# One load for the square weights, x on ScalarE's queue, the rotation table in two pieces, and zeros multiplied on TensorE ahead of the first weights

## Chip, cores and metric

The kernel runs on all 8 cores of one Trainium2 chip, the same program on each with its own two sequences of the batch; no core talks to another. The metric is the device time of the slowest core, in microseconds (us). Engines are named as in the profile: PE is TensorE (PEld its weight loads), DVE VectorE, ACT ScalarE, POOL GpSimd, SP SyncE; SPq is SP while it issues a DMA.

## What is computed

A retention layer with a rotary scheme, then a mixture-of-experts layer, each normed and added to its input. The reference, cut to what matters here (16 sequences of 256 tokens, 128 channels, 16 heads of 8):

```python
Q = jnp.einsum('bsd,hud->bshu', ln(x), WQ)      # K and V the same way
Q = xpos_rotate(Q); K = xpos_rotate(K)          # pairs turned by cos/sin of the position
QK = jnp.einsum('bihd,bjhd->bhij', Q, K) * decay_mask(s, scale)
R = group_norm(jnp.einsum('bhij,bjhd->bihd', QK, V), gamma, beta)
x = x + ln(R @ WO)
x = x + ln(ffn(ln(x)))     # ffn: router, top 2 of 16 experts, silu(gate)*up, down, shared expert
```

## The kernel before

Each core holds two sequences, called batches b = 0 and 1. A batch is two tiles r = 0, 1 of 128 tokens in the partitions; `x[b]` is 128 x 512: two tiles by token, then the same two by channel (transposed on the host), so that TensorE can use them without a transposition.

All inputs are loaded at the start by one queue, SP's, in the order in which `load` is called at lines 393 to 406. Each load is one `dma_start` of 128 rows and has its own semaphore `ld_...`, which the first user waits for: `w_in` (the weights of Q and K and the centring matrix, 192 KB), `x[0]` by token and by channel (128 KB each, `ld_x0` and `ld_xt0`), `wv_in` (64 KB), `rot` (the rotation table, 512 KB), `mask`, `ident`, `x[1]` (256 KB, `ld_x1`), `d_in` (640 KB, `ld_downs`), the gates, the ups and small ones.

The order of each engine's work is written out by hand in the table `STAGES`, one list per engine; an engine works through its list strictly in order, and each stage waits for the semaphores of its inputs. At the start:

- TensorE: `centre_wqk` multiplies the Q and K weights by the centring matrix (line 425, waits for `ld_qk`), `centre_wv` does it for V (line 429, waits for `ld_wv`), `project_qk.0.0` and `.0.1` (line 437) and `project_v.0.0`, `.0.1` (line 447) project the first batch, then the same for the second, once x[1] is there, then `prefix` (line 457). `warm` (line 421) multiplies zeros; before the change it stands only further down in the list. A matmul of 4-byte numbers is two records in the trace, so "x2" is one matmul.
- ScalarE: loads its table, `take_wqk` (line 589) copies the centred weights out of PSUM, `take_v` (line 601), `row_means.0` (line 608, waits for `ld_downs`), then `take_qk.1.0` and `.1.1` (line 594), which scale the second batch's projections.
- VectorE: `x_stats.0`, `x_aggr.0` (lines 735, 741), `wv_head_sums` and `centre_wv_heads` (lines 752, 756: the rest of V's centring), `rotate.0.0`, `rotate.0.1` (lines 767, 769: wait for `ld_rot`), `rotate_sum.0.0` (line 774), `x_stats.1` (waits for `ld_x1`), `rotate_sum.0.1`, `x_aggr.1`, and further down `rotate_whole.1` (lines 782, 783) and `apply` (line 794).
- GpSimd: fills `zeros` (line 969), `x_rstd.0` (lines 985, 987), `outer_pool.0.0.0` (line 724, waits for the rotated keys and for v), `x_rstd.1`, which waits for `x_aggr.1`, and so on.

Of the kernel before, what the change touches and what calls it, by code (L numbers as in the profile page):

```python
# [26 lines left out]
P = 128  # L27
# [23 lines left out]
def constants():  # L51

    pos = np.arange(S, dtype=np.float32)
    expo = np.arange(0, DH, 2, dtype=np.float32) / np.float32(DH)
    angle = (np.float32(10.0) ** (np.float32(-4.0) * expo)).astype(np.float32)
    turn = (pos[:, None] * angle[None, :]).astype(np.float32).astype(np.float64)
    cos, sin = np.cos(turn), np.sin(turn)
    scale = (1.0 - 2.0 ** (-5.0 - np.arange(H))).astype(np.float64)


    grow = scale[None, :] ** (np.arange(S)[:, None] - S // 2)
    c = np.zeros((S, 2, H, DH))
    s = np.zeros((S, 2, H, DH))
    for n, w in enumerate((grow, 1.0 / grow)):
        c[:, n, :, 0::2] = cos[:, None, :] * w[:, :, None]
        c[:, n, :, 1::2] = cos[:, None, :] * w[:, :, None]
        s[:, n, :, 0::2] = -sin[:, None, :] * w[:, :, None]
        s[:, n, :, 1::2] = sin[:, None, :] * w[:, :, None]
    c = c.reshape(P, R * 2 * D)
    s = s.reshape(P, R * 2 * D)  # L70
    before = np.triu(np.ones((P, P)), 1)
    count = np.broadcast_to(np.arange(E), (P, E))
    rotation = np.concatenate([c, s], axis=1).astype(np.float32)
    masks = np.concatenate([before, count], axis=1).astype(np.float32)
# [15 lines left out]
    pe="""  # L90
        centre_wqk centre_wv project_qk.0.0 project_qk.0.1 project_v.0.0 project_v.0.1 project_qk.1.0
        project_qk.1.1 project_v.1.0 project_v.1.1 prefix.0.0.0 prefix.0.0.1 prefix.0.1.0 prefix.0.1.1 warm.1
# [14 lines left out]
    act="""  # L107
        sqrt_table.0 take_wqk take_v.0.0 take_v.0.1 row_means.0 take_qk.1.0 take_qk.1.1 centre_rows.0 take_v.1.0
        take_v.1.1 row_means.1 row_means.2 centre_rows.1 up_high.0 head_square.0.0 head_square.0.1 up_high.1
# [42 lines left out]

def build(nc, qk_w, wv_w, ident_in, x_in, rotation, masks, gates, ups, downs, affine, router_bias, sel_in, out):
    fp32 = mybir.dt.float32
# [6 lines left out]
    with ExitStack() as ctx:  # L161
        def sb(name, shape, dt=fp32):
            return ctx.enter_context(nc.sbuf_tensor(name, shape, dt))
# [4 lines left out]
        def pb(name):  # L168
            return ctx.enter_context(nc.psum_tensor(name, [P, 512], fp32))


        w_in = sb("w_in", [P, 3 * D])
        wqk_in, centre = w_in[:, 0:2 * D], w_in[:, 2 * D:]
        wv_in = sb("wv_in", [P, D])
        ident = sb("ident", [P, P])
        rot = sb("rot", [P, 2, R, 2 * D])
        mask = sb("mask", [P, P + E])
# [111 lines left out]
                "high_act", "high_dve", "qk_sb", "rot_ab", "rot_whole", "qk_done", "qk_whole")  # L289
        LOADS = ("qk", "x0", "xt0", "wv", "rot", "mask", "ident", "x1", "downs", "gates", "ups", "affine", "rbias", "sel")  # L290
        sems = {k: ctx.enter_context(nc.semaphore(k)) for k in list(PER) + list(ONCE) + [f"ld_{k}" for k in LOADS]}

# [95 lines left out]
        @block.sync  # L388
        def _(sp):
            def load(name, dst, src):  # L390
                sp.dma_start(dst, src).then_inc(sems[f"ld_{name}"], 16)

            load("qk", w_in[:, :], qk_w)
            load("x0", x[0][:, 0:R, :], x_in[0, :, 0:R, :])
            load("xt0", x[0][:, R:, :], x_in[0, :, R:, :])
            load("wv", wv_in[:, :], wv_w)
            load("rot", rot[:, :, :, :], rotation.rearrange("p (c r n) -> p c r n", c=2, r=R))
            load("mask", mask[:, :], masks)
            load("ident", ident[:, :], ident_in)
# [12 lines left out]
        @block.tensor
        def _(pe):
            mm = nc.tensor.matmul

            def warm(later):
# [4 lines left out]
                mm(bank_c[:, 0:P], zeros[:, 0:P], zeros[:, 0:P], start=True, stop=True)  # L421

            def centre_wqk():
                pe.wait_ge(sems["ld_qk"], 16)
                mm(bank_a[:, 0:2 * D], centre, wqk_in, start=True, stop=True).then_inc(sems["wqk_ps"], 1)

            def centre_wv():
                pe.wait_ge(sems["ld_wv"], 16)
                mm(bank_s0[:, 0:D], centre, wv_in[:, :], start=True, stop=True).then_inc(sems["wv_ps"], 1)

            def project_qk(b, r):
                if b == 0 and r == 0:
                    pe.wait_ge(sems["wqk_sb"], 1)
                    pe.wait_ge(sems["ld_xt0"], 16)
                if b == 1 and r == 0:
                    pe.wait_ge(sems["ld_x1"], 16)
                mm(bank_qk[b][r][:, 0:2 * D], x[b][:, R + r, :], wqk[:, :], start=True,
                   stop=True).then_inc(sems["qk_ps"], 1)

            def project_v(b, r):  # L440
                if b == 0 and r == 0:
                    pe.wait_ge(sems["wv_done"], 1)
                    pe.wait_ge(sems["ld_xt0"], 16)
                if b == 1 and r == 0:
# [109 lines left out]
            def down(b, n, r):  # L554
# [19 lines left out]
        def _(act):  # L574
            Copy, Identity, Square = ACT.Copy, ACT.Identity, ACT.Square
            activate = nc.scalar.activation


            def sqrt_table(n):
# [128 lines left out]
            def var_y2(b, r):  # L708
                for t in range(R):
                    if t == r or bank_out[b][t] is bank_out[b][r]:  # L710
                        act.wait_ge(sems[f"down_ps{t}"], upto(f"down_ps{t}", b))
                variance(y2_v[b], r, y2_sq[b], bank_out[b][r][:, tile(r)], root_eps[:, :]).then_inc(sems["y2_var"], 1)

            run(dict(sqrt_table=sqrt_table, silu_table=silu_table, take_wqk=take_wqk, take_qk=take_qk, take_v=take_v, head_root=head_root,
                     y_root=y_root, ln2_root=ln2_root, y2_root=y2_root, row_means=row_means, centre_rows=centre_rows,
# [13 lines left out]
        def _(dve):  # L729
# [30 lines left out]
            def rotate(b, r):  # L760

                if b == 0 and r == 0:
                    dve.wait_ge(sems["ld_rot"], 16)
                dve.wait_ge(sems["x_rstd"], upto("x_rstd", b))
                dve.wait_ge(sems["qk_ps"], upto("qk_ps", b, r + 1))
                both, scale = bank_qk[b][r][:, 0:2 * D], ln1_r[b][:, r:r + 1]
                nc.vector.scalar_tensor_tensor(heads(rot_b[b][:, r, :], 2), heads(both, 2)[:, :, ::-1], scale,
                                               heads(rot[:, 1, r, :], 2), ALU.mult, ALU.mult)
                nc.vector.scalar_tensor_tensor(rot_a[b][:, r, :], both, scale, rot[:, 0, r, :], ALU.mult, ALU.mult
                                               ).then_inc(sems["rot_ab"], 1)  # L770
# [5 lines left out]
            def rotate_whole(b):  # L776

                dve.wait_ge(sems["qk_sb"], R)
                dve.wait_ge(sems["ld_rot"], 16)
                flat = lambda a: a.rearrange("p r n -> p (r n)")  # L780
                both = flat(qk_in[b][:, :, :])
                tt(heads(flat(rot_b[b][:, :, :]), 2), heads(both, 2)[:, :, ::-1], heads(flat(rot[:, 1, :, :]), 2), ALU.mult)
                tt(flat(rot_a[b][:, :, :]), both, flat(rot[:, 0, :, :]), ALU.mult).then_inc(sems["rot_whole"], 1)

# [338 lines left out]
```

## Time and profile before

| | |
|---|---|
| time, median of 3 runs | 67.12 us (66.98 to 67.16) |
| the profiled execution's own time | 67.12 us |
| its span on the slowest core (core 4) | 65.3 us |
| spans of the eight cores | 64.1 to 65.3 us |
| busy, core 4: PE, DVE, ACT, POOL | 51.4, 41.9, 38.6, 38.3 us |
| DMA | 3.77 MB, all loads on one queue; DMA work up to about 16.5 us |

The span counts from the first to the last instruction; 1.8 us of the time lie around it. A row of the timeline gives the start (us from the span's start), the length, the engine, line and operation, output and inputs, and in brackets how long the engine was idle before it and what ended that. The chain of waits is followed back from the last instruction. The windows give each engine's busy time in a stretch, then the granted TensorE clock, the mean busy share of the 16 DMA engines and the GB/s moved.

### The profile page before, as it was taken

The page shows a single profiled execution, that of the slowest core. Times are in us where ns is not written, and L with a number is a line of the kernel's source. Part 1 is how long each engine was busy: PE and PEld are TensorE (multiplying, and loading weights), DVE is VectorE, ACT ScalarE, POOL GpSimd, SP SyncE. Part 2 cuts the span into 40 slices and gives each one's busy share as a digit, 9 for nine tenths or more (in the row PEclk, how much of TensorE's full clock was granted, in tenths as well). Part 3 has the DMA queues.
Part 4 walks back from the last instruction along what each step waited for, and adds up shares of the span by engine and source line. Part 5 has one row for each costly group of instructions (what it writes and reads, how often), then busy time and mean ns, then how long its engine had stood idle before and what let it go on. Part 6 is the DMA issues. An engine that isn't in the chain of part 4 may idle for free.

```text
span 65.3 us, 1196 instructions; the slowest of 8 cores (64.1 to 65.3 us)
## 1 busy us (share of the span) xinstructions
PE 51.4 (79%) x332; PEld 43.3 (66%) x332; DVE 41.9 (64%) x122; ACT 38.6 (59%) x131; POOL 38.3 (59%) x62
## 2 busy tenths in 40 slices
PE   0070597995999960999959999999999999999800
PEld 0030585841586320569938999998999999999700
DVE  0031079997999999958999894688373024356350
ACT  5310003189993269416839689995655866959620
POOL 6605001699999994499170023599537977898000
PEclk9999999999999999558999999999999999999995
DMA  0619999994000000000000000000000000000102
GB/s 0 201 28 178 315 306 298 306 334 135 2 0 0 0 0 0 0 5 0 15 0 0 0 0 0 0 0 0 5 10 0 0 0 0 0 0 10 66 14 80
DMA packets 2214, 3.77 MB, mean 58 GB/s; under 512 B 512, under 2 KB 1536, under 8 KB 2208
## 3 DMA queue, kind: packets, MB, share of 16 engines
q1 hardware_dynamic: 2208, 3.70, 19.4%
q8 instruction: 3, 0.05, 0.3%
q14 instruction: 3, 0.02, 0.1%
HBM read 3.43 MB, written 0.26 MB: 57 GB/s over the span
## 4 chain that ended last, share of the span: by engine, by line
PE 48%; DVE 25%; DMA 8%; issue 7%; ACT 4%; POOL 2%; SPq 2%; DVEq 0%; ACTq 0%; POOLq 0%
DMA wv_in<-in_wv 8%; PE bank_a L565 6%; PE bank_s L565 5%; DVE qs L794 3%; PE bank_u L497 3%; PE bank_u L499 3%; PE bank_u L498 3%; PE bank_c L552 3%; DVE ret_f L822 3%; DVE ret L801 3%; ACT y_sq L667 3%; PE bank_s L457 3%; DVE qk L774 2%; DVE dp L808 2%; POOL ln_r L987 2%
## 5 line engine op out<-in xcount | busy, mean ns | idle before, releaser
L724 POOL TENSOR_TENSOR kv<-qk,v 128x512 f32<-128x512 f32 x6 | 6.7, 1140 | 5.0 <-ACT v L601 5.0
L457 PE MATMUL bank_s<-kv,mask 128*128 128x512 f32 x16 | 8.9, 673 | 0.8 <-POOL kv L724 0.8
L700 ACT ACTIVATE cbc<-bank_c 128x256 f32<-128x256 f32 x16 | 6.1, 383 | 4.0 <-PE bank_c L552 3.9
L945 DVE TENSOR_TENSOR hid<-bank_u,part 128x256 f32<-128x256 f32 x8 | 3.4, 424 | 7.1 <-PE bank_a L565 4.1
L1073 POOL TENSOR_TENSOR part<-sil,cbc 128x256 f32<-128x256 f32 x8 | 5.8, 730 | 1.2 <-ACT cbc L700 1.1
L1073 POOL TENSOR_TENSOR hid<-part,cbc 128x256 f32<-128x256 f32 x8 | 5.8, 732 | 0.8 <-ACT cbc L700 0.6
L565 PE MATMUL bank_a<-d_centred,hid 128*128 128x128 f32 x36 | 6.2, 274 | 0.0
L497 PE MATMUL bank_u<-xm_hi,w_up 128*128 128x256 f32 x18 | 5.8, 323 | 0.0
L457 PEld LDWEIGHTS bank_s<-kv,mask 128*128 128x128 f32 x16 | 2.8, 207 | 4.2 <-POOL kv L724 2.3
L552 PE MATMUL bank_c<-comb_t,sel 128*128 128x256 f32 x16 | 5.3, 330 | 0.0
L565 PE MATMUL bank_s<-d_centred,hid 128*128 128x128 f32 x36 | 5.3, 274 | 0.0
L794 DVE TENSOR_TENSOR qs<-bank_s,qk 128x1024 f32<-128x1024 f32 x4 | 4.8, 1214 | 0.7 <-PE bank_s L457 0.7
L565 PEld LDWEIGHTS bank_a<-d_centred,hid 128*128 128x128 f32 x36 | 5.2, 191 | 0.0
L421 PEld LDWEIGHTS bank_c<-zeros 128*128 128x128 f32 x36 | 4.5, 192 | 1.0 <-issue 1.0
L499 PE MATMUL bank_u<-xm_lo,w_up 128*128 128x256 f32 x18 | 5.1, 282 | 0.0
L498 PE MATMUL bank_u<-xm_hi,w_up 128*128 128x256 f32 x18 | 5.1, 282 | 0.0
L421 PE MATMUL bank_c<-zeros 128*128 128x128 f32 x36 | 4.7, 277 | 0.0
L565 PEld LDWEIGHTS bank_s<-d_centred,hid 128*128 128x128 f32 x36 | 4.7, 191 | 0.0
L601 ACT ACTIVATE v<-bank_y,ln_r 128x128 f32<-128x128 f32 x4 | 1.2, 363 | 5.7 <-PE bank_y L447 5.7
L1045 POOL TENSOR_TENSOR hot_p<-hot,prob 128x64 f32<-128x64 f32 x2 | 0.6, 293 | 6.0 <-ACT prob L690 4.8
L801 DVE TENSOR_REDUCE ret<-qs 128x128 f32<-128x1024 f32 x2 | 4.0, 2021 | 0.0
L945 DVE TENSOR_TENSOR part<-bank_u,sil 128x256 f32<-128x256 f32 x8 | 3.1, 418 | 1.4 <-PE bank_u L499 1.4
(173 smaller groups left out, 163.9 us busy)
## 6 DMA issues: line engine op xcount, KB each, us to landing
d_in<-in_downs SPq DMA_DIRECT2D x1, 640.0 KB, 8.3
g_in<-in_gates SPq DMA_DIRECT2D x1, 584.0 KB, 9.7
u_in<-in_ups SPq DMA_DIRECT2D x1, 576.0 KB, 11.1
rot<-in_rotation SPq DMA_DIRECT2D x1, 512.0 KB, 6.3
x<-in_x SPq DMA_DIRECT2D x2, 128.0 KB, 4.1
x<-in_x SPq DMA_DIRECT2D x1, 256.0 KB, 6.9
result<-x SPq DMA_DIRECT2D x2, 128.0 KB, 1.7
w_in<-in_qk SPq DMA_DIRECT2D x1, 192.0 KB, 2.6
```

Of the source, the lines that this page charges most:

```text
L421: mm(bank_c[:, 0:P], zeros[:, 0:P], zeros[:, 0:P], start=True, stop=True)
L457: m = mm(bank_state[h][:, :], before, kv[b][r][h][:, :], start=(r == 0), stop=(r == R - 1))
L497: mm(dst, low[:, cols], xm_hi[b][:, :], start=True, stop=False)
L498: mm(dst, high[:, cols], xm_hi[b][:, :], start=False, stop=False)
L499: return mm(dst, high[:, cols], xm_lo[b][:, :], start=False, stop=True)
L552: mm(bank_c[:, 0:N], sel[:, tile(j)], comb_t[b][:, :], start=True, stop=True).then_inc(sems["c_ps"], 1)
L565: mm(bank_out[b][r][:, tile(r)], hid[n][:, tile(r)], w_down[:, tile(n)], start=(n == 0 and (alone or r == 0)), stop=(n == UNITS - 1 and (a ...
L700: activate(cbc[j][:, :], bank_c[:, 0:N], Copy).then_inc(sems["cbc_done"], 1)
L724: return engine.tensor_tensor(kv[b][r][h][:, :].rearrange("p (h u v) -> p h u v", u=DH, v=DH), k.unsqueeze(3).broadcast_to([P, HH, DH, DH] ...
L794: tt(qs[b][h][:, :, :].rearrange("p r (n v) -> p r n v", v=DH), heads(bank_state[h][:, :]).unsqueeze(1).broadcast_to([P, R, HH * DH, DH]), ...
L945: tt(dst[:, :], bank_up[(b * UNITS + n) % 2][:, 0:N], other[:, :], ALU.mult).then_inc(up_used(b, n)[0], 1)
L1073: tt(dst[:, :], other[:, :], cbc[n - 1][:, :], ALU.mult).then_inc(weight_used(b, n)[0], 1)
```

## The change

The input tensor of V's weights is appended to that of Q, K and the centring matrix: one load of 256 KB (`w_in`, 128 x 512) in place of 192 and 64 KB. x[0] comes in one load of 256 KB, issued by ScalarE as its first instruction (`load_x.0`), in place of two of 128 KB from SP. The rotation table is laid out by tile and loaded in two pieces of 256 KB, `ld_rot0` and `ld_rot1`; `rotate.0.r` waits for its piece, `rotate_whole.1` for both. On TensorE, four `warm.0`, four matmuls of 32 rows each into four banks (`warm_rows`) and four of 32 columns each (`warm_columns`), all of zeros, stand ahead of `centre_wqk`; `centre_wv` moves behind the two `project_qk`. The lists of VectorE and GpSimd are as they were, and what is computed is the same.

```diff
@@ STAGES
-        centre_wqk centre_wv project_qk.0.0 project_qk.0.1 project_v.0.0 project_v.0.1 project_qk.1.0
+        warm.0 warm.0 warm.0 warm.0 warm_rows warm_columns
+        centre_wqk project_qk.0.0 project_qk.0.1 centre_wv project_v.0.0 project_v.0.1 project_qk.1.0
...
-        sqrt_table.0 take_wqk take_v.0.0 take_v.0.1 row_means.0 take_qk.1.0 take_qk.1.1 centre_rows.0 take_v.1.0
+        load_x.0 sqrt_table.0 take_wqk take_v.0.0 take_v.0.1 row_means.0 take_qk.1.0 take_qk.1.1 centre_rows.0 take_v.1.0
@@ sync
             load("qk", w_in[:, :], qk_w)
-            load("x0", x[0][:, 0:R, :], x_in[0, :, 0:R, :])
-            load("xt0", x[0][:, R:, :], x_in[0, :, R:, :])
-            load("wv", wv_in[:, :], wv_w)
-            load("rot", rot[:, :, :, :], rotation.rearrange("p (c r n) -> p c r n", c=2, r=R))
+            for r in range(R):
+                load(f"rot{r}", rot[:, r, :, :], rotation.rearrange("p (r c n) -> p r c n", c=2, r=R)[:, r, :, :])
@@ tensor
+            def warm_rows():
+                pe.wait_ge(sems["zero_ready"], 1)
+                for g, bank in enumerate((bank_u0, bank_u1, bank_g, bank_c)):
+                    rows = slice(32 * g, 32 * g + 32)
+                    mm(bank[:, 0:P], zeros[rows, 0:P], zeros[rows, 0:P], start=True, stop=True)
+
+            def warm_columns():
+                pe.wait_ge(sems["zero_ready"], 1)
+                for g in range(4):
+                    mm(bank_c[32 * g:32 * g + 32, 0:P], zeros[:, 0:32], zeros[:, 0:P], start=True, stop=True)
...
             def centre_wv():
-                pe.wait_ge(sems["ld_wv"], 16)
-                mm(bank_s0[:, 0:D], centre, wv_in[:, :], start=True, stop=True).then_inc(sems["wv_ps"], 1)
+                pe.wait_ge(sems["ld_qk"], 16)
+                mm(bank_s0[:, 0:D], centre, wv_in, start=True, stop=True).then_inc(sems["wv_ps"], 1)
@@ scalar
+            def load_x(b):
+                act.dma_start(x[b][:, :, :], x_in[b]).then_inc(sems[f"ld_x{b}"], 16)
@@ vector, rotate
-                if b == 0 and r == 0:
-                    dve.wait_ge(sems["ld_rot"], 16)
+                if b == 0:
+                    dve.wait_ge(sems[f"ld_rot{r}"], 16)
```

TensorE's list from its start; before, `centre_wv` (bank_s) stands second and no zeros are multiplied:

```order
L425 MATMUL bank_a<-w_in 128x256 [waits ld_qk]
L429 MATMUL bank_s<-wv_in,w_in 128x128 [waits ld_wv]
L437 MATMUL bank_u<-wqk,x 128x256 [waits ld_xt0,wqk_sb]
L437 MATMUL bank_u<-wqk,x 128x256
L447 MATMUL bank_y<-wv,x 128x128 [waits ld_xt0,wv_done]
L447 MATMUL bank_y<-wv,x 128x128
L437 MATMUL bank_g<-wqk,x 128x256 [waits ld_x1]
```

The same place in the changed kernel:

```order
L419 MATMUL bank_c<-zeros 128x128 [waits zero_ready] x4
L425 MATMUL bank_u<-zeros 128x128 [waits zero_ready]
L425 MATMUL bank_u<-zeros 128x128
L425 MATMUL bank_g<-zeros 128x128
L425 MATMUL bank_c<-zeros 128x128
L430 MATMUL bank_c<-zeros 32x128 [waits zero_ready]
L430 MATMUL bank_c<-zeros 32x128 x3
L434 MATMUL bank_a<-w_in 128x256 [waits ld_qk]
L446 MATMUL bank_u<-wqk,x 128x256 [waits ld_x0,wqk_sb]
L446 MATMUL bank_u<-wqk,x 128x256
L438 MATMUL bank_s<-w_in 128x128 [waits ld_qk]
L456 MATMUL bank_y<-wv,x 128x128 [waits ld_x0,wv_done]
```

Twelve matmuls of zeros have come ahead of the first one of weights, and V's centring now stands behind both projections of Q and K. VectorE's list at that place is unchanged, with the reduction of `bank_s` ahead of the first rotation; in the changed kernel it reads:

```order
L747 BN_STATS x_st<-x 128x6 [waits ld_x0]
L753 BN_AGGR x_mv<-x_st 128x2 [waits x_st]
L764 TENSOR_REDUCE wv_sum<-bank_s 128x16 [waits wv_ps]
L768 SCALAR_TENSOR_TENSOR wv<-wv_sum,bank_s 128x128 [waits wv_sum_done]
L779 SCALAR_TENSOR_TENSOR rot_b<-bank_u,ln_r,rot 128x256 [waits qk_ps,x_rstd,ld_rot0]
```

What moved is what `wv_ps` stands for: it comes two projections later than in the list before.

SP's list of loads before, then in the changed kernel:

```order
L391 DMA w_in<-in_qk 128x384
L391 DMA x<-in_x 128x256 x2
L391 DMA wv_in<-in_wv 128x128
L391 DMA rot<-in_rotation 128x1024
L391 DMA mask<-in_masks 128x144
L391 DMA ident<-in_ident 128x128
L391 DMA x<-in_x 128x512
L391 DMA d_in<-in_downs 128x1280
```

```order
L391 DMA w_in<-in_qk 128x512
L391 DMA rot<-in_rotation 128x512 x2
L391 DMA mask<-in_masks 128x144
L391 DMA ident<-in_ident 128x128
L391 DMA x<-in_x 128x512
L391 DMA d_in<-in_downs 128x1280
```

SP issues two loads fewer ahead of x[1]; the x of the first batch has gone to ScalarE.

## Rows read from the trace of the kernel before

**Rows 1.** The page: span, and GB/s moved in 40 equal slices.
```profile
span 65.3 us, 1196 instructions; the slowest of 8 cores (64.1 to 65.3 us)
...
GB/s 0 201 28 178 315 306 298 306 334 135 2 0 0 0 0 0 0 5 0 15 0 0 0 0 0 0 0 0 5 10 0 0 0 0 0 0 10 66 14 80
```

**Rows 2.** The cores: span and mean granted TensorE clock.
```profile
core 3: 64.1 us, clock 0.990
core 4: 65.3 us, clock 0.963
```

**Rows 3.** The chain of waits, core 4: start, length, what.
```profile
2.12 5.04 DMA wv_in<-in_wv
7.20 0.80 PE bank_s L429 x2
8.00 0.87 PE bank_u L437 x2
...
34.96 1.18 PE bank_c L421 x10
```

**Rows 4.** Timeline of core 4, 0 to 9.5 us.
```profile
0.74 0.31 POOL L969 MEMSET zeros<- 128x256 f32 x1 [0.29 <-POOLq L1116]
0.74 0.38 SPq L391 DMA_DIRECT2D w_in<-in_qk  x1
...
1.18 0.90 SPq L391 DMA_DIRECT2D x<-in_x  x2
...
3.35 1.22 PE L425 MATMUL bank_a<-w_in 128*128 128x256 f32 x2 [3.35 <-DMA w_in<-in_qk]
...
4.31 0.49 DVE L735 BATCH_NORM_STATS2 x_st<-x 128x6 f32<-128x128 f32 x2 [4.31 <-DMA x<-in_x]
...
4.61 0.38 ACT L589 ACTIVATE wqk<-bank_a 128x256 f32<-128x256 f32 x1 [2.38 <-PE bank_a L425]
...
7.20 0.80 PE L429 MATMUL bank_s<-wv_in,w_in 128*128 128x128 f32 x2 [2.63 <-DMA wv_in<-in_wv]
...
8.03 0.29 DVE L752 TENSOR_REDUCE wv_sum<-bank_s 128x16 f32<-128x128 f32 x1 [2.96 <-PE bank_s L429]
8.36 0.29 DVE L756 SCALAR_TENSOR_TENSOR wv<-wv_sum,bank_s 128x128 f32<-128x128 f32 x1
9.01 0.48 DVE L767 SCALAR_TENSOR_TENSOR rot_b<-bank_u,ln_r,rot 128x256 f32<-128x256 f32 x1 [0.36 <-DMA rot<-in_rotation]
```

**Rows 5.** Timeline of core 4, 10.5 to 15.5 us.
```profile
10.60 0.41 DVE L774 TENSOR_TENSOR qk<-rot_a,rot_b 128x256 f32<-128x256 f32 x1
...
10.94 0.47 DVE L735 BATCH_NORM_STATS2 x_st<-x 128x6 f32<-128x128 f32 x2
...
11.33 1.19 DVE L774 TENSOR_TENSOR qk<-rot_a,rot_b 128x256 f32<-128x256 f32 x1
...
12.76 0.28 POOL L985 TENSOR_TENSOR ln_e<-x_mv,eps_t 128x2 f32<-128x2 f32 x1 [0.52 <-DVE x_mv L741]
12.84 0.31 ACT L608 ACTIVATE row_scrap<-d_in 128x128 f32<-128x128 f32 x1 [1.55 <-DMA d_in<-in_downs]
...
14.38 0.47 ACT L594 ACTIVATE qk_in<-bank_g,ln_r 128x256 f32<-128x256 f32 x1 [0.27 <-POOL ln_r L987]
...
15.25 1.07 DVE L782 TENSOR_TENSOR rot_b<-qk_in,rot 128x512 f32<-128x512 f32 x1 [0.40 <-ACT qk_in L594]
```

**Rows 6.** Windows of core 4; the last two columns: DMA share, GB/s.
```profile
2.50:3.00 0.50, 0.00 (x0) 0.00 (x0) 0.00 (x0) 0.00 (x0) 0.16 (x1) 1.00 1.00 354
3.50:4.00 0.50, 0.50 (x2) 0.35 (x2) 0.00 (x0) 0.00 (x0) 0.00 (x0) 1.00 0.04 10
...
3.00:6.00 3.00, 1.22 (x2) 0.50 (x2) 0.73 (x4) 0.38 (x1) 0.70 (x2) 1.00 0.58 93
```

**Rows 7.** Timelines of two other cores: core 3, then core 1.
```profile
5.37 0.80 PE L429 MATMUL bank_s<-wv_in,w_in 128*128 128x128 f32 x2 [1.01 <-DMA wv_in<-in_wv]
...
10.83 0.70 PE L437 MATMUL bank_g<-wqk,x 128*128 128x256 f32 x2 [1.23 <-DMA x<-in_x]
```

More of the change, by code:

```diff
@@ L68, in constants @@
         s[:, n, :, 1::2] = sin[:, None, :] * w[:, :, None]
-    c = c.reshape(P, R * 2 * D)
-    s = s.reshape(P, R * 2 * D)
+    c = c.reshape(P, R, 2 * D)
+    s = s.reshape(P, R, 2 * D)
     before = np.triu(np.ones((P, P)), 1)
     count = np.broadcast_to(np.arange(E), (P, E))
-    rotation = np.concatenate([c, s], axis=1).astype(np.float32)
+    rotation = np.stack([c, s], axis=2).reshape(P, R * 4 * D).astype(np.float32)
     masks = np.concatenate([before, count], axis=1).astype(np.float32)
@@ L150, in run, with build @@
         stages[stage](*(int(n) for n in which))
-def build(nc, qk_w, wv_w, ident_in, x_in, rotation, masks, gates, ups, downs, affine, router_bias, sel_in, out):
+def build(nc, qk_w, ident_in, x_in, rotation, masks, gates, ups, downs, affine, router_bias, sel_in, out):
     fp32 = mybir.dt.float32
@@ L169, in pb @@
             return ctx.enter_context(nc.psum_tensor(name, [P, 512], fp32))
-        w_in = sb("w_in", [P, 3 * D])
-        wqk_in, centre = w_in[:, 0:2 * D], w_in[:, 2 * D:]
-        wv_in = sb("wv_in", [P, D])
+        w_in = sb("w_in", [P, 4 * D])
+        wqk_in, centre, wv_in = w_in[:, 0:2 * D], w_in[:, 2 * D:3 * D], w_in[:, 3 * D:]
         ident = sb("ident", [P, P])
-        rot = sb("rot", [P, 2, R, 2 * D])
+        rot = sb("rot", [P, R, 2, 2 * D])
         mask = sb("mask", [P, P + E])
@@ L289, in build @@
                 "high_act", "high_dve", "qk_sb", "rot_ab", "rot_whole", "qk_done", "qk_whole")
-        LOADS = ("qk", "x0", "xt0", "wv", "rot", "mask", "ident", "x1", "downs", "gates", "ups", "affine", "rbias", "sel")
+        LOADS = ("qk", "x0", "rot0", "rot1", "mask", "ident", "x1", "downs", "gates", "ups", "affine", "rbias", "sel")
         sems = {k: ctx.enter_context(nc.semaphore(k)) for k in list(PER) + list(ONCE) + [f"ld_{k}" for k in LOADS]}
@@ L433, in project_qk @@
                     pe.wait_ge(sems["wqk_sb"], 1)
-                    pe.wait_ge(sems["ld_xt0"], 16)
+                    pe.wait_ge(sems["ld_x0"], 16)
                 if b == 1 and r == 0:
@@ L442, in project_v @@
                     pe.wait_ge(sems["wv_done"], 1)
-                    pe.wait_ge(sems["ld_xt0"], 16)
+                    pe.wait_ge(sems["ld_x0"], 16)
                 if b == 1 and r == 0:
@@ L567, in down @@
                    ).then_inc(sems[f"down_ps{r}"], 1)
-            run(dict(warm=warm, centre_wqk=centre_wqk, centre_wv=centre_wv, project_qk=project_qk, project_v=project_v,
+            run(dict(warm=warm, warm_rows=warm_rows, warm_columns=warm_columns, centre_wqk=centre_wqk, centre_wv=centre_wv, project_qk=project_qk, project_v=project_v,
                      prefix=prefix, reduce_pe=reduce_pe, turn_ret=turn_ret, project_out=project_out, turn_xm=turn_xm,
@@ L712, in var_y2 @@
                 variance(y2_v[b], r, y2_sq[b], bank_out[b][r][:, tile(r)], root_eps[:, :]).then_inc(sems["y2_var"], 1)
-            run(dict(sqrt_table=sqrt_table, silu_table=silu_table, take_wqk=take_wqk, take_qk=take_qk, take_v=take_v, head_root=head_root,
+            run(dict(load_x=load_x, sqrt_table=sqrt_table, silu_table=silu_table, take_wqk=take_wqk, take_qk=take_qk, take_v=take_v, head_root=head_root,
                      y_root=y_root, ln2_root=ln2_root, y2_root=y2_root, row_means=row_means, centre_rows=centre_rows,
@@ L767, in rotate @@
                 nc.vector.scalar_tensor_tensor(heads(rot_b[b][:, r, :], 2), heads(both, 2)[:, :, ::-1], scale,
-                                               heads(rot[:, 1, r, :], 2), ALU.mult, ALU.mult)
-                nc.vector.scalar_tensor_tensor(rot_a[b][:, r, :], both, scale, rot[:, 0, r, :], ALU.mult, ALU.mult
+                                               heads(rot[:, r, 1, :], 2), ALU.mult, ALU.mult)
+                nc.vector.scalar_tensor_tensor(rot_a[b][:, r, :], both, scale, rot[:, r, 0, :], ALU.mult, ALU.mult
                                                ).then_inc(sems["rot_ab"], 1)
@@ L778, in rotate_whole @@
                 dve.wait_ge(sems["qk_sb"], R)
[L779 to L783, printed above, removed]
+                for r in range(R):
+                    dve.wait_ge(sems[f"ld_rot{r}"], 16)
+                pairs = lambda a: a.rearrange("p r (n v) -> p r n v", v=2)
+                both = qk_in[b][:, :, :]
+                tt(pairs(rot_b[b][:, :, :]), pairs(both)[:, :, :, ::-1], pairs(rot[:, :, 1, :]), ALU.mult)
+                tt(rot_a[b][:, :, :], both, rot[:, :, 0, :], ALU.mult).then_inc(sems["rot_whole"], 1)
             def outer_dve(b, r, h):
@@ L1099 @@
     shared = {
-        "qk": np.concatenate([wq.T, wk.T, centre], axis=1),
-        "wv": wv.T,
+        "qk": np.concatenate([wq.T, wk.T, centre, wv.T], axis=1),
         "ident": ident,
@@ L1116 @@
     nc = _bacc.Bacc("TRN2", target_bir_lowering=False, num_devices=1)
-    order = ("qk", "wv", "ident", "x", "rotation", "masks", "gates", "ups", "downs", "affine", "router_bias", "sel")
+    order = ("qk", "ident", "x", "rotation", "masks", "gates", "ups", "downs", "affine", "router_bias", "sel")
     args = [nc.dram_tensor(f"in_{n}", maps[0][f"in_{n}"].shape, mybir.dt.float32, kind="ExternalInput").ap() for n in order]
```

## The prediction, made before the changed kernel ran

> **What bounds the kernel now.** I read the spans first, then the chain of waits, the timeline of the start, the windows. The slowest core's span is 65.3 us and the profiled execution's time 67.12, which is the median of the runs too: 1.8 us lie around the span, so what the span loses or gains is added to 67.12 [rows 1, 2]. The chain starts with a DMA, not with an engine: 5.04 us until `wv_in` lands at 7.16, then V's centring on TensorE, the projections of Q and K, and the first rotation on VectorE at 9.01 [rows 3]. In the timeline [rows 4] TensorE stands still from 4.6 to 7.2 us for 64 KB of weights, although Q and K could be projected from about 5.0: w_in has landed at 3.35 and its centred form is in SBUF at 4.61 + 0.38. The rotation then found its table only just landed (0.36 us idle, put down to `rot`). So two landings end together: wv_in and rot.
>
> Why do they land so late? The windows show 354 GB/s at 2.5 to 3.0 us, but 10 GB/s at 3.5 to 4.0 and 93 over the whole of 3.0 to 6.0 [rows 6]; the page's slices show it as 28 and 178 between 201 and 315 [rows 1]. The DMA share is 0.04 in that half microsecond: the DMA engines have nothing to do, though four loads have been issued by then. What has moved until then is about the first two loads (192 + 128 KB). The dip has two possible readings. Either the loads behind the first two are handed to the DMA engines late, one by one, so that small loads starve them; or the dip belongs to this time of the program whatever is loaded. The trace does not settle it; the change is a bet on the first.
>
> A second pair of landings lies close behind. x[1] is first used at 10.94, straight after VectorE's `rotate_sum.0.0` (10.60 + 0.41) [rows 5], so the first rotation can come earlier only as far as x[1] does: it is used 1.9 us behind the first rotation. And ScalarE stands idle 1.55 us for `d_in`, starts at 12.84, needs some 1.3 us for `row_means.0`, and begins `take_qk.1.0` at 14.38, 0.27 us after it could; VectorE's `rotate_whole.1` at 15.25 waited 0.40 us for that [rows 5].
>
> **The change, part by part.** All starts below are core 4's.
>
> Zeros. They can start at 0.74 + 0.31 = 1.05 [rows 4]. TensorE runs at its lower level (1.2 GHz) at the start by its durations: a matmul of 128 x 256 as two records takes 0.87 us from start to start, of 128 columns half of it, 0.43; the ten records of zeros at 35 us, five matmuls, take 1.18, so 0.24 each, at 2.4 GHz [rows 3]. Four `warm` are 4 x 0.43 = 1.7 us, to 2.8. The trace has no tiled matmul. A group of four costs at least one (0.43), if all run beside each other, at most four (1.7), if none do. I take 1.1 for each group, the middle, since two records of one tile must follow each other anyway. End: 2.8 + 1.1 + 1.1 = 5.0; bounds 3.6 and 6.2.
>
> The Trainium skill (TensorE: Matmul & The Clock Gate, Part 3) puts four row tiles side by side at 3.07 times the speed of four in turn; by that figure a group would be an estimated 0.56 us and the zeros would end at 3.9, and the landing below would decide. No row here shows it.
>
> Square weights and x. Together they are 512 KB, issued by two engines at about 0.74, sharing the DMA engines. The first two loads of before, 320 KB, had landed by 4.31 (the start of `x_stats`), w_in alone by 3.35 [rows 4]. The other 192 KB at 354 GB/s [rows 6] are 0.55 us: both land at about 4.8 if the dip does not catch them. If it does, they land like the first 512 KB of before, whose last piece, wv_in, came at 7.16 on core 4 and 5.37 on core 3 [rows 3, 7]. I take 4.8. So `centre_wqk` starts at max(4.8, 5.0) = 5.0, 1.65 us later than before. What covers that: TensorE's 2.6 us of idling.
>
> From there on TensorE's level decides, because VectorE's list has `wv_head_sums` ahead of the first rotation, and `centre_wv` now follows both projections. At 2.4 GHz: `centre_wqk` 0.70 (a like matmul on core 1 [rows 7]), `take_wqk` 0.38, 0.1 between: 6.2; two projections 2 x 0.47 (twice the zeros' 0.24): 7.1; `centre_wv` about 0.5: 7.6; VectorE's two 0.29 with their gaps, 0.65 [rows 4]: the first rotation at 8.25 instead of 9.01, 0.76 us earlier. At 1.2 GHz the same sum is 5.0 + 1.26 + 0.38 + 0.1 + 1.74 + 0.83 + 0.65 = 9.96, 0.95 later than now. The zeros keep TensorE at work for four microseconds without a break, and core 1's matmul at 10.83 stood at the higher level after about as much work with a break; so I take the higher level for the projections.
>
> The other moves cost nothing visible: ScalarE's issue of x delays its table load by some 0.4 us, and its first real work starts at 4.61 [rows 4]; the rotation's second piece is needed 0.8 us after the first; SP's other loads go out 0.9 us earlier.
>
> x[1] and d_in. The bytes ahead of x[1] are the same as before (1160 KB), so they gain only what the dip gives back. With 512 KB there at 4.8 instead of 7.16 and pieces of 256 KB behind them, I take 0.8 us. Then x[1] is there at about 10.1 and VectorE asks for it at 8.25 + 1.9 = 10.15: not in the way. d_in at 12.0 lets `take_qk.1.0` start at 13.4, its other input, `x_rstd.1`, at 14.38 - 0.76 = 13.6: not in the way either.
>
> The sum. 0.76 us earlier on core 4, of which I keep 0.6 for the slowest of eight cores, each with its own landings. Behind the first rotation the engines run a fixed list that is bound by VectorE, GpSimd and later TensorE, and shifts as a whole. 67.12 - 0.6 = 66.5.
>
> **The rivals.**
>
> (a) Pinned by x[1] and d_in. If the dip belongs to the time, these land as now. `row_means.0` then ends at 14.1, `take_qk.1.0` gains under 0.3, all of it lost on cores with a late d_in: 67.0, between 66.9 and 67.2. For it: same bytes, and 93 GB/s whatever is queued. Against: the DMA engines' share of 0.04, idle rather than slow.
>
> (b) The first weights come too late, which ends slower. w_in holds 64 KB more and shares the DMA engines with x, and the chain now hangs on both. If they land at 5.4 to 7.2 like the first 512 KB of before, the first rotation is at 7.2 + (8.25 - 5.0) = 10.4 on the worst core, at 8.6 on the best; or TensorE is still at the lower level: 9.96. It costs from the point where `centre_wqk` starts after 5.8 at 2.4 GHz or after 4.05 at 1.2. Price 0.6 to 1.4 us on the slowest core: 67.9, at most 68.5. For it: one late core of eight suffices, and the new list is 0.95 us longer at 1.2 GHz. Against: the two loads are the first in their queues, as the two quick ones of before were.
>
> The Trainium skill (DMA: Bandwidth & Descriptors, "Issuing engines are not separate DMA queues") speaks against one part of the change: loads issued by another engine run on the same 16 DMA engines and save only issuing time. That is the mechanism of (b); by it the x on ScalarE's queue brings no bandwidth, only the issue slot of 0.45 us (two took 0.90) [rows 4], and takes it from w_in.
>
> (c) The zeros cost nothing and the dip is gone. The zeros end at 3.6, `centre_wqk` starts at 4.3, the first rotation is at 7.5, x[1] at 9.4 or earlier: gain 1.3 to 1.5, 65.7.
>
> **How the numbers follow.** Forecast (66.5, own range 66.1 to 66.8): 0.35. (c), 65.7: 0.18. (a), 67.0: 0.17. (b), 67.9: 0.30. A measurement here tells 0.3%, 0.2 us, from no change. Faster by more than that: forecast and (c), 0.53. Within: nearly all of (a), 0.17. Slower: (b), 0.30. The range from 65.6 to 67.9 leaves out half of (b)'s upper end and little of (c).
>
> **What the profile of the changed kernel would show.** That the square weights and x land by 5.0: `centre_wqk`'s start, and whether TensorE's zeros or a DMA ended its wait. The tiled matmuls: the zeros' rows end by 3.6, 5.0 or 6.2. TensorE's level: `project_qk` 0.47 or 0.87 us apart. The dip: GB/s between 3 and 6 us, well above 93. The first rotation at 8.25, x_stats of x[1] at 10.15 with no DMA named, `take_qk.1.0` at 13.6. The forecast is wrong if `centre_wqk` starts after 5.8, if the rotation waits for `wv_head_sums` behind slow projections, or if x[1] ends VectorE's wait.

## The result: slower by 1.5 per cent, and the profile after

| | before | after |
|---|---|---|
| time, median of 20 runs each | 67.17 us (66.31 to 67.83) | 68.20 us (67.42 to 68.82) |
| ratio | | 1.015 (1.0118 to 1.0181) |
| the profiled execution's own time, its span | 67.12, 65.3 us (core 4) | 68.02, 66.2 us (core 3) |
| first rotation, cores 0 to 7 | 8.4 to 9.3 us | 7.9 to 11.0 us |

The change costs 1.0 us. The forecast was 66.5 and the range ended at 67.9, so the result lies above both. What lies around the span is 1.8 us as before. In some executions the cores of a die run slower throughout, so every ratio here is taken from the undisturbed ones alone. The page of the changed kernel, against [rows 1]:

```profile
span 66.2 us, 1243 instructions; the slowest of 8 cores (63.9 to 66.2 us)
...
GB/s 0 127 272 191 244 307 261 333 285 55 0 0 0 0 0 10 0 5 0 5 0 0 0 0 0 0 10 0 5 0 0 0 0 0 0 10 0 66 14 79
```

The transfers did what the change bets on: the slice of 28 GB/s is gone. Yet the spans went apart: five cores are 0.8 to 2.1 us longer, one is as before, core 4 is 0.3 and core 7 is 1.4 us shorter:

```profile
core 3: 66.2 us, clock 1.000
core 4: 65.0 us, clock 0.974
...
core 7: 63.9 us, clock 0.968
```

The chain of waits of core 3, the slowest (start, length, what), against [rows 3]:

```profile
0.74 5.49 DMA w_in<-in_qk
6.28 1.24 PE bank_a L434 x2
7.54 0.39 ACT wqk L601
7.97 2.08 PE bank_u L446 x4
10.05 0.44 PE bank_s L438 x2
10.51 0.30 DVE wv_sum L764
```

Before, the chain hung on `wv_in` and then had 1.8 us to the rotation. Now it hangs on `w_in`, which took 5.49 us, and the whole way from the first centring to the rotation lies behind it: 4.76 us. The timeline of core 3 shows the same stretch with its zeros, against [rows 4, 5]:

```profile
1.10 2.08 PE L419 MATMUL bank_c<-zeros 128*128 128x128 f32 x8 [1.10 <-POOL zeros L982]
...
3.11 0.58 PE L425 MATMUL bank_u<-zeros 32*128 32x128 f32 x2
...
3.13 0.58 PE L425 MATMUL bank_c<-zeros 32*128 32x128 f32 x1
...
3.85 0.66 PE L430 MATMUL bank_c<-zeros 128*32 128x128 f32 x8
...
6.28 1.22 PE L434 MATMUL bank_a<-w_in 128*128 128x256 f32 x2 [1.78 <-DMA w_in<-in_qk]
6.45 0.49 DVE L747 BATCH_NORM_STATS2 x_st<-x 128x6 f32<-128x128 f32 x2 [6.45 <-DMA x<-in_x]
...
7.97 2.08 PE L446 MATMUL bank_u<-wqk,x 128*128 128x256 f32 x4 [0.47 <-ACT wqk L601]
...
9.84 0.63 PE L438 MATMUL bank_s<-w_in 128*128 128x128 f32 x2
10.51 0.29 DVE L764 TENSOR_REDUCE wv_sum<-bank_s 128x16 f32<-128x128 f32 x1 [3.30 <-PE bank_s L438]
...
11.04 0.48 DVE L779 SCALAR_TENSOR_TENSOR rot_b<-bank_u,ln_r,rot 128x256 f32<-128x256 f32 x1
...
12.95 0.48 DVE L747 BATCH_NORM_STATS2 x_st<-x 128x6 f32<-128x128 f32 x2
...
16.32 0.47 ACT L606 ACTIVATE qk_in<-bank_g,ln_r 128x256 f32<-128x256 f32 x1 [1.87 <-POOL ln_r L1000]
```

The zeros end at 4.5, then TensorE waits 1.78 us for w_in; x follows 0.17 us behind. The two projections take 2.08 us, the lower level. VectorE waits 3.30 us for V's centring, though `bank_u`, which it wants to rotate, is full before `bank_s`. x[1] and `d_in` end no wait. Core 7 is what the forecast had in mind for every core:

```profile
4.51 0.99 PE L434 MATMUL bank_a<-w_in 128*128 128x256 f32 x2
...
5.97 1.13 PE L446 MATMUL bank_u<-wqk,x 128*128 128x256 f32 x4 [0.47 <-ACT wqk L601]
...
7.89 0.48 DVE L779 SCALAR_TENSOR_TENSOR rot_b<-bank_u,ln_r,rot 128x256 f32<-128x256 f32 x1
```

Its w_in was there when the zeros ended, its projections took 1.13 us (2.4 GHz), its rotation came at 7.89 and its span is the shortest. The other seven cores ran the projections in 2.08 us. Their centring started at 4.83 to 6.28 and the rotation 4.76 us behind, at 9.60 to 11.04 (before: 8.36 to 9.30).

### The profile page after: what moved, and what is told of

Its sections match the earlier page's. It is cut to its first block, busy times and chain, and to the rows that moved or that the text cites. A ratio compares the mean times of both kernels' runs of the same rounds, so it can differ in the third digit from the quotient of the medians.

```text
span 66.2 us, 1243 instructions; the slowest of 8 cores (63.9 to 66.2 us)
## 1 busy us (share of the span) xinstructions
PE 54.9 (83%) x356; PEld 45.6 (69%) x356; DVE 41.5 (63%) x122; ACT 38.6 (58%) x131; POOL 38.3 (58%) x62
## 4 chain that ended last, share of the span: by engine, by line
PE 46%; DVE 29%; DMA 8%; issue 7%; ACT 3%; POOL 2%; DVEq 0%; ACTq 0%; POOLq 0%
DMA w_in<-in_qk 8%; DVE qs L807 7%; PE bank_a L574 6%; PE bank_s L574 5%; PE bank_u L506 3%; PE bank_u L508 3%; PE bank_u L507 3%; PE bank_c L561 3%; PE bank_u L446 3%; DVE ret_f L835 3%; DVE ret L814 3%; DVE dp L821 2%; DVE qk L786 2%; POOL ln_r L1000 2%; PE bank_a L434 2%
## 5 line engine op out<-in xcount | busy, mean ns | idle before, releaser
L419 PE MATMUL bank_c<-zeros 128*128 128x128 f32 x44 | 6.8, 306 | 1.1 <-POOL zeros L982 1.1
L419 PEld LDWEIGHTS bank_c<-zeros 128*128 128x128 f32 x44 | 6.3, 216 | 2.1 <-POOL zeros L982 1.1
L747 DVE BATCH_NORM_STATS2 x_st<-x 128x6 f32<-128x128 f32 x4 | 1.0, 282 | 6.4 <-DMA x<-in_x 6.4
```

## The experiments

The ratios are to the kernel before, run beside them: 66.79 us for the first four kernels, 67.04 for the next four, 66.78 for the last three. The expectations name the theories by letters; behind each stands in words what came out. All kernels compute the whole result.

**Back to the old order on TensorE alone.**

```diff
-        centre_wqk project_qk.0.0 project_qk.0.1 centre_wv project_v.0.0
+        centre_wqk centre_wv project_qk.0.0 project_qk.0.1 project_v.0.0
```

> The changed kernel with V's centring put back straight behind that of Q and K on TensorE; loads and zeros stay. Theory A (TensorE's order at its lower level is what costs: the first rotation comes 4.76 us behind the start of centre_wqk, since wv_head_sums stands ahead of it and waits for a matmul behind both projections): the rotation comes about 3.0 us behind that start, 1.8 us earlier, until x[1] or d_in pin it; 66.6 to 67.3. Theory B (the late landing of w_in, 4.5 to 6.3 us, is what costs, whatever follows): 67.9 to 68.3, at most 0.3 better than the changed kernel.

66.31 us, 0.9936 (0.9898 to 0.9974): one move back turns 1.5% slower into 0.6% faster, a little more than the first theory allowed. Timeline of its core 5, with projections at the same lower level:

```profile
5.43 1.22 PE L434 MATMUL bank_a<-w_in 128*128 128x256 f32 x2 [0.92 <-DMA w_in<-in_qk]
...
6.44 0.64 PE L438 MATMUL bank_s<-w_in 128*128 128x128 f32 x2
...
7.12 2.07 PE L446 MATMUL bank_u<-wqk,x 128*128 128x256 f32 x4
...
8.49 0.48 DVE L779 SCALAR_TENSOR_TENSOR rot_b<-bank_u,ln_r,rot 128x256 f32<-128x256 f32 x1 [0.77 <-PE bank_u L446]
```

The rotation stands 3.06 us behind the first centring instead of 4.76, because it waits for the first projection only, while the second still runs. The order costs 1.015 less 0.9936, 0.0214 of 67.17, 1.4 us; the two ways differ by 1.7 us.

**The zeros left out.**

```diff
-        warm.0 warm.0 warm.0 warm.0 warm_rows warm_columns
```

> The changed kernel without the twelve matmuls of zeros at the start. Theory A/B (the zeros end at 4.5, before w_in lands, and seldom lift TensorE's level in time): the slowest core stays, 68.0 to 68.5; every core takes the projections at 0.87 us each. Theory C (the zeros themselves cost, by TensorE's queue or by the level that they spoil later): 67.3 to 67.8.

68.29 us, 1.0235 (1.017 to 1.030). The centring started at 4.24 to 5.42, the projections ran at the lower level on all cores, the rotation came 4.77 us behind, at 9.01 to 10.19. Without zeros nothing is gained, so they are not what the change costs. The latest rotation is 0.85 us earlier than in the profile of the changed kernel, and the time is no shorter: the slowest core here, core 4, lost 1.1 us further on, to TensorE's clock (shown in the next section).

**x[0] in one load, but on SP's queue, second behind w_in.**

```diff
-        load_x.0 sqrt_table.0 take_wqk
+        sqrt_table.0 take_wqk
...
             load("qk", w_in[:, :], qk_w)
+            load("x0", x[0][:, :, :], x_in[0])
```

> The changed kernel with x[0] as one load of 256 KB on SP's queue, second behind w_in, nothing on ScalarE's queue. Theory B1 (w_in lands late because it shares the DMA engines with x from the other queue): w_in lands at 3.5 to 3.9, centre_wqk starts behind the zeros at 4.5, x lands at about 5.5, the time is 67.2 to 67.7. Theory B2 (512 KB need their time in the dip of 3 to 6 us, whatever queue): w_in early, x at 6 or later, the projections wait for x instead of the weights; 68.0 to 68.6.

67.25 us, 1.0052 (1.0007 to 1.0097). The centring started at 4.43 on all eight cores, straight behind the zeros: w_in was there in time everywhere. Taking x off ScalarE's queue is worth 1.015 less 1.0052, 0.65 us. The rotation stood at 9.20 on five cores (lower level) and at 7.53 to 7.74 on three (higher level); with the late order the slow ones decide.

**Eight `warm` ahead instead of four.**

```diff
-        warm.0 warm.0 warm.0 warm.0 warm_rows warm_columns
+        warm.0 warm.0 warm.0 warm.0 warm.0 warm.0 warm.0 warm.0 warm_rows warm_columns
```

> The changed kernel with eight full matmuls of zeros in place of four, so that TensorE is busy without a break until about 6.2 us at its lower level. Theory A (level): most cores are at 2.4 GHz for the projections, the rotation comes 3.4 us behind the start of centre_wqk on them, which starts at 6.2 at the latest; 67.2 to 67.8, and fewer cores with late rotations. Theory B: centre_wqk starts later on the cores with early weights, nothing is won: 68.2 to 68.8.

67.47 us, 1.0102 (1.0069 to 1.0134). The zeros now run to 6.1 at most; the centring started at 5.30 to 6.14 and the rotation 3.1 to 3.6 us behind it; the projections took 1.13 us, the higher level, on all eight cores. At 8.39 to 9.76 it was still no earlier than in the kernel before: what the level gave, the longer zeros took. The forecast's premise, the higher level, can be had, but not at its price.

**Both repairs together: x on SP's queue and the old order, with the zeros.**

```diff
-        centre_wqk project_qk.0.0 project_qk.0.1 centre_wv project_v.0.0
+        centre_wqk centre_wv project_qk.0.0 project_qk.0.1 project_v.0.0
...
-        load_x.0 sqrt_table.0 take_wqk
+        sqrt_table.0 take_wqk
...
+            load("x0", x[0][:, :, :], x_in[0])
```

> Both repairs: x[0] as one load on SP behind w_in, and V's centring straight behind that of Q and K; zeros and the rest of the change stay. Theory A (the two costs are apart and add up: late w_in by sharing, long way to the rotation by the order): centre_wqk starts behind the zeros at 4.43 on all cores, the rotation about 3.05 us later at 7.5, x[1] at 9.5 to 10.3 takes over as the last input on some cores; 65.7 to 66.1, less than e1_wv_early (66.31). Theory D (with the order repaired the start is pinned by x[1] and d_in already): the same as e1_wv_early within 0.2.

65.70 us, 0.9863 (0.9791 to 0.9934), faster than both kernels. Timeline of core 1:

```profile
1.18 0.42 SPq L391 DMA_DIRECT2D x<-in_x  x1
...
4.43 1.22 PE L435 MATMUL bank_a<-w_in 128*128 128x256 f32 x2
...
5.45 0.64 PE L439 MATMUL bank_s<-w_in 128*128 128x128 f32 x2
...
6.12 1.87 PE L447 MATMUL bank_u<-wqk,x 128*128 128x256 f32 x4
...
7.50 0.48 DVE L780 SCALAR_TENSOR_TENSOR rot_b<-bank_u,ln_r,rot 128x256 f32<-128x256 f32 x1 [0.77 <-PE bank_u L447]
```

Even at the lower level the rotation is at 7.50; over the cores it stands at 6.61 to 7.50. From the changed kernel, the order repaired gives 1.4 us, the queue 0.65, both 1.93 (1.015 less 0.9863): within the intervals, the two costs add up.

**The same without zeros.** The edit is that of the kernel just shown, with the line of the zeros left out too.

> The same without the zeros. w_in should land at 3.6 to 3.9 and the projections then wait for x[0] (x_stats.0 at 4.4 to 5.4 with x on SP). Theory A: the zeros hold centre_wqk back to 4.43 by 0.6 us and give the higher level only to a few cores, so without them the rotation is at about 7.2 (bound by x[0] or w_in) or as late as the table; 65.6 to 66.1, equal to f1_sp_early within 0.3. Theory E (the zeros' effect on the level is worth something on the slowest core): 66.2 to 66.8.

66.06 us, 0.9899 (0.9812 to 0.9987). The centring started at 3.47 to 4.23, so w_in had landed by then without any engine in its way.

**The kernel before, with the new order on TensorE alone.**

```diff
-        centre_wqk centre_wv project_qk.0.0 project_qk.0.1 project_v.0.0
+        centre_wqk project_qk.0.0 project_qk.0.1 centre_wv project_v.0.0
```

> The kernel before with the changed kernel's order on TensorE alone: V's centring behind the two projections of Q and K, loads as before, no zeros. Theory A (the order costs only where V's weights are there together with Q's and K's): wv_in lands at 5.4 to 7.2, the projections end at 6.7 to 6.8, so the centring waits for its load or 1.3 us at most, and the rotation for its table at 8.4 to 9.3; the same as before, 66.6 to 67.0. Theory F (the order costs its 1.7 us anywhere): 67.8 to 68.4.

66.78 us, 0.9981 (0.9933 to 1.0029): no difference. V's centring started at 6.8 to 8.0 instead of 5.4 to 7.2, on six cores without a wait for its weights. On core 1 they landed at about 6.0, and the centring stood behind the projections, which had waited for x:

```profile
5.96 2.05 PE L437 MATMUL bank_u<-wqk,x 128*128 128x256 f32 x4 [1.51 <-DMA x<-in_x]
...
7.80 0.63 PE L429 MATMUL bank_s<-wv_in,w_in 128*128 128x128 f32 x2
...
9.00 0.48 DVE L767 SCALAR_TENSOR_TENSOR rot_b<-bank_u,ln_r,rot 128x256 f32<-128x256 f32 x1
```

Yet the rotations stand at 8.43 to 9.24 against 8.36 to 9.30. The centring of Q and K starts at 3.2 to 3.6 here, so even a way of 4.8 us ends at 8.0 to 8.4, and x or the table, which land late in this kernel, put the rotation no earlier in the old order either. The order that costs 1.4 us in the changed kernel costs nothing in this one. It became dear when the first centring moved to 4.5 to 6.3 us and V's weights, which the old order would have used at once, came with it.

**Two queues against one, without zeros.** This is the changed kernel with the old order and without zeros; against the last but one it differs in the queue of x alone.

```diff
-        warm.0 warm.0 warm.0 warm.0 warm_rows warm_columns
-        centre_wqk project_qk.0.0 project_qk.0.1 centre_wv project_v.0.0
+        centre_wqk centre_wv project_qk.0.0 project_qk.0.1 project_v.0.0
```

> e1_wv_early without the zeros: square weights and x from two queues, V's centring early. Theory A: w_in lands at 4.2 to 5.5, the rotation follows 3.05 us later, 66.0 to 66.5; the zeros are worth nothing on the slowest core. Theory E: 66.7 to 67.1.

66.65 us, 0.9987 (0.9932 to 1.0041). Core 6 with x on ScalarE's queue:

```profile
5.40 0.80 PE L433 MATMUL bank_a<-w_in 128*128 128x256 f32 x1 [5.40 <-DMA w_in<-in_qk]
5.54 0.29 DVE L746 BATCH_NORM_STATS2 x_st<-x 128x6 f32<-128x128 f32 x1 [5.54 <-DMA x<-in_x]
```

and core 6 of the kernel with x on SP's queue:

```profile
4.12 1.22 PE L434 MATMUL bank_a<-w_in 128*128 128x256 f32 x2 [4.12 <-DMA w_in<-in_qk]
...
4.62 0.49 DVE L747 BATCH_NORM_STATS2 x_st<-x 128x6 f32<-128x128 f32 x2 [4.62 <-DMA x<-in_x]
```

The bytes are the same, and x was issued 0.45 us earlier on its own queue, yet w_in landed 0.1 to 1.6 us later over the eight cores (4.32 to 5.40 against 3.47 to 4.23) and x itself 0.3 us earlier on three cores and 0.4 to 1.0 us later on five (4.48 to 5.54 against 4.22 to 4.86). Two more profiles without zeros agree on w_in: 4.24 to 5.42 with two queues (the second experiment), 3.65 to 4.25 with one (the repeat below). In time it is 0.6 us, with intervals that overlap; the 0.65 us of the third experiment, whose intervals do not, are the firmer figure. The same order and loads with the zeros gave 0.9936, 0.3 us less, again within the intervals. The Trainium skill (DMA: Bandwidth & Descriptors, "Issuing engines are not separate DMA queues") says that loads issued by another engine run on the same DMA engines and save only the issuing time; the trace agrees in that x, issued 0.45 us earlier, was no earlier on five cores of eight, and shows a loss for w_in besides.

**The best one again, and the one without zeros again.** Both as above.

> The kernel of f1_sp_early again, in more rounds: x[0] on SP behind w_in, V's centring early, with the zeros. 65.6 to 66.0 and a ratio of 0.98 to 0.99 to the kernel before.

65.82 us, 0.9858 (0.9806 to 0.991), the same as the first time. What ends waits now, core 3, its slowest at 64.0 us:

```profile
10.24 0.48 DVE L748 BATCH_NORM_STATS2 x_st<-x 128x6 f32<-128x128 f32 x2 [0.60 <-DMA x<-in_x]
10.26 0.30 PEld L447 LDWEIGHTS bank_g<-wqk,x 128*128 128x128 f32 x2 [2.04 <-DMA x<-in_x]
```

x[1] has become the next landing in the way, by up to 0.93 us on a core.

> The kernel of f2_sp_early_nozeros again, in the same rounds. Theory A (the zeros bring the higher level to some cores and cost the others 0.6 us of waiting, so they cancel): within 0.3 of g1_again. Theory E (the zeros are worth something on the slowest core once w_in is early): 0.3 to 0.8 more than g1_again.

65.94 us, 0.9879 (0.9808 to 0.9951). With zeros 0.9863 and 0.9858, without 0.9899 and 0.9879: the intervals overlap both times, so whether the zeros are worth 0.1 to 0.3 us in this version stays open. All four pairs that differ by the zeros alone point the same way, though: the kernel with them is the faster, by 0.6 us in the changed kernel, 0.3 with the old order, 0.2 and 0.1 here.

**The best one, with its first 512 KB in four loads** of 192, 128, 128 and 64 KB on SP's queue, as before the change.

```diff
-            load("qk", w_in[:, :], qk_w)
-            load("x0", x[0][:, :, :], x_in[0])
+            load("qk", w_in[:, 0:3 * D], qk_w[:, 0:3 * D])
+            load("x0", x[0][:, 0:R, :], x_in[0, :, 0:R, :])
+            load("xt0", x[0][:, R:, :], x_in[0, :, R:, :])
+            load("wv", wv_in, qk_w[:, 3 * D:])
```

> f1_sp_early with its first 512 KB cut into four loads as before the change (192, 128, 128 and 64 KB, all on SP, in that order); table in two pieces, zeros and V's centring early. Theory S (small loads starve the DMA engines, since each is handed over late): the dip of 3 to 6 us returns, about 100 to 130 GB/s as before against 199 to 257 with square loads, V's weights land at 5.4 to 7.2, 66.5 to 67.2. Theory T (the dip belongs to something else, for instance the long table load of before): 200 GB/s or more from 3 to 6 us, 65.6 to 66.1.

66.16 us, 0.9932 (0.9889 to 0.9975). The windows of core 4 (busy time by engine, granted clock, DMA share, GB/s), against [rows 6]:

```profile
3.50:4.00 0.50, 0.50 (x12) 0.28 (x12) 0.34 (x2) 0.00 (x0) 0.00 (x0) 1.00 0.00 0
...
3.00:6.00 3.00, 2.64 (x20) 1.42 (x20) 0.74 (x4) 0.38 (x1) 0.90 (x2) 1.00 0.55 144
```

The same windows of the first version of the best kernel, core 4, whose first 512 KB are two loads:

```profile
3.50:4.00 0.50, 0.50 (x12) 0.28 (x12) 0.00 (x0) 0.00 (x0) 0.00 (x0) 1.00 1.19 270
...
3.00:6.00 3.00, 2.75 (x22) 1.79 (x22) 0.89 (x5) 0.38 (x1) 0.01 (x1) 1.00 1.03 224
```

With four small loads the dip is back. Between 3.5 and 4.0 us the eight cores moved 0 to 172 GB/s, two of them nothing, against 193 to 406 with two loads; over 3 to 6 us it was 112 to 181 against 195 to 259. V's centring went back to 5.4 to 7.0 us. So the dip goes with the number and the sizes of the first loads, not with the time in the program. It costs 0.0074 of the time, about 0.5 us, in this version, with intervals that just overlap; the time lies between the ranges of the two theories. Why small loads cause it stays open: the DMA engines were idle on core 4, but on core 2 their share was 0.97 at 69 GB/s.

## Why the prediction was wrong, step by step

**Held.** The bound of the kernel before: the landings and the way to the first rotation. The first reading of the dip: over 3 to 6 us the cores moved 90 to 138 GB/s before and 198 to 257 after, and four small loads bring it back. x[1] was asked for 1.9 us behind the rotation, as worked out, and neither it nor d_in was in the way on the slowest core; `take_qk.1.0` waited for `x_rstd.1`. The way from the centring to the rotation was right at either level: 3.25 us predicted and 3.38 measured at 2.4 GHz, 4.96 and 4.76 at 1.2 GHz.

**Failed: "I take the higher level for the projections."** One core of eight had it, seven did not. The working held the price of the other case (0.95 us later on core 4, 9.96; measured 9.60, with the centring at 4.83, nearly as forecast) and gave it away on a comparison with core 1's matmul at 10.83, 0.70 us long [rows 7]. That row was the exception in its own trace: on each of the seven other cores the same matmul took 1.22 us, the lower level, as on core 4:

```profile
10.94 1.22 PE L437 MATMUL bank_g<-wqk,x 128*128 128x256 f32 x2 [0.38 <-DMA x<-in_x]
```

This step alone is enough to lose the gain: with x on SP's queue every centring started at 4.43, earlier than forecast, and with five cores at the lower level the kernel was still 0.5% slower than before. The metric asks for the slowest of eight cores, so a condition that one core meets and seven miss counts as missed. The old order would have been safe at both levels (3.06 us behind the centring at 1.2 GHz), as the first experiment shows. That the projections' second half now delays what VectorE needs first was seen and priced, but as a matter of the level alone.

**Failed: "I take 4.8" for w_in and x.** The centring started at 4.51 to 6.28, latest on the slowest core, and on all but core 7 behind w_in. The rate came from [rows 6] of a single queue; two queues were slower for the same bytes. With x on SP's queue w_in was there before the zeros ended on every core. What this step costs without the other was not run; at the higher level core 3 would have rotated at an estimated 6.28 + 3.38 = 9.66, 0.4 us behind the latest of before.

**Mis-sized: the rival that happened, (b).** It named both mechanisms, a late landing or the lower level, and priced them as one or the other: 0.6 to 1.4 us on the slowest core. Both came at once on core 3: 6.28 + 4.76 = 11.04, 1.74 us later than the latest rotation before. That the time rose by 1.0 and not by 1.7 us comes from a step that also failed, "shifts as a whole". From the first rotation to the end core 3 took 66.2 - 11.04 = 55.2 us, and core 4 of the kernel before 65.3 - 9.01 = 56.3. For 17 us the step held: TensorE's first matmul on `ret_n` comes 17.18 to 17.31 us behind the rotation on all sixteen cores of the two profiles. From there to its first on `xm` it is 7.02 us on core 3 and 8.11 on core 4. The windows behind that, core 3 after the change (the column before the last two is the granted clock):

```profile
24.00:27.00 3.00, 1.93 (x6) 0.68 (x4) 3.00 (x5) 1.94 (x6) 3.00 (x3) 1.00 0.02 5
27.00:30.00 3.00, 1.77 (x8) 1.10 (x8) 2.97 (x8) 1.88 (x5) 1.10 (x4) 1.00 0.01 3
```

and core 4 before it:

```profile
24.00:27.00 3.00, 0.71 (x3) 0.69 (x4) 2.96 (x8) 2.05 (x4) 1.18 (x2) 0.89 0.00 0
27.00:30.00 3.00, 3.00 (x11) 1.97 (x11) 2.26 (x2) 1.52 (x7) 2.92 (x5) 0.54 0.01 3
```

Core 4 had 0.71 us of work for TensorE between 24 and 27 us, and was then granted 0.54 of the clock while TensorE had work without a break. On core 3, some 2 us later in its program, that did not happen. The other cores agree: where the granted clock stayed at 1.00 from 24 to 33 us (cores 3, 5 and 6 after the change, core 3 before), the stretch from `ret_n` to `xm` took 7.02 to 7.03 us; on the twelve others it took 7.27 to 8.11. So a fall of the clock costs 0.25 to 1.1 us here.

How late a core is does not decide by itself whether it comes. In the kernel without zeros cores 2 and 4 both rotated at 9.91. TensorE's rows from 18.4 to 27.1 us start within 0.02 us of each other, with 0.81 and 0.79 us of work between 24 and 27. (Before that, between 13.6 and 18.6 us, core 2's matmuls were the slower ones, 0.78 us in the mean against 0.62, and left no gap where core 4 had one of 0.86 us.) Core 2 kept its clock (the window, and the matmul on `xm`):

```profile
27.00:30.00 3.00, 2.90 (x17) 2.20 (x18) 3.00 (x7) 1.85 (x8) 2.13 (x4) 1.00 0.01 3
...
34.13 0.30 PE L501 MATMUL bank_a<-ident,xm 128*128 128x128 f32 x1 [1.17 <-DVE xm L897]
```

Core 4 did not:

```profile
27.00:30.00 3.00, 2.91 (x8) 1.81 (x9) 2.32 (x5) 0.86 (x3) 2.14 (x4) 0.55 0.01 3
...
35.20 0.30 PE L501 MATMUL bank_a<-ident,xm 128*128 128x128 f32 x1 [0.84 <-DVE xm L897]
```

Their spans are 65.1 and 66.1 us. What decides on the fall stays open. The six cores of these three profiles that rotated after 10.1 us lost at most 0.3 us to it, so a late core may be spared more often, but no run shows that this is more than chance.

**Mis-sized: the zeros.** A group of four tiles was taken at 1.1 us; the rows took 0.8 and the columns 0.7, and the zeros ended at 4.5 instead of 5.0. It cost nothing, since w_in came later. The Trainium skill's estimate for a row group (TensorE: Matmul & The Clock Gate, Part 3, by which I had worked out 0.56) was the nearer one: the trace has the four tiles starting within 0.03 us of each other and the group done in 0.8 us.

## What to carry to other kernels

When a load is merged so that an operand arrives early, look again at every order that was harmless because the operand used to be late: the consumer of that operand may now wait for work that is put ahead of it. Before one row is taken as the sign of a level, read the same row on every core. Price a step at both levels of TensorE's clock, and for a metric that takes the slowest of eight cores use the dearer one, unless every core shows the other. In this kernel the first loads did best few and large, in one queue and in the order of use; measure the landing on each core before zeros or an order are built around it.

## What the runs showed of the hardware

- With four loads of 192, 128, 128 and 64 KB at the start a core moved 0 to 172 GB/s at 3.5 to 4.0 us, with two of 256 KB 193 to 406, on the same queue and with the same bytes.
- Two loads of 256 KB issued together by two engines land later than the same two issued by one: w_in by 0.1 to 1.6 us on every core, and x by 0.35 us in the mean in spite of an issue 0.45 us earlier. Why is not settled; no run changed the size or the start of the second queue's load.
- The granted clock reads 1.00 at the start of the span, while the durations there are those of the lower level: four further `warm` put the end of the zeros off by 1.71 us, 0.43 each, and a 128 x 256 matmul takes 1.22, against 0.24 and 0.70 at the higher one. In these profiles only the durations tell the level at the start.
- TensorE at work from 1.10 to 4.5 us, with two gaps of 0.22 us at the changes of tile shape, was followed by projections at the lower level on seven of eight cores, which had stood idle for 0.3 to 1.8 us between. With x on SP's queue none stood idle, and still five of eight had the lower level. With the zeros prolonged, to an end at 5.3 to 6.1 us, all eight cores had the higher one.
- Two cores of one execution whose TensorE rows had started within 0.02 us of each other from 18.4 to 27.1 us were 1.1 us apart seven microseconds later: the granted clock fell to 0.55 on one and stayed at 1.00 on the other.
